# An mLSTM mix whose row maxima come from a matmul, and expert results that are stored and gathered

## The chip, the cores and the metric

The kernel runs on one core of one Trainium2 chip. The metric is the device time of one execution in microseconds (us), the median of the runs shown.

## What is computed

Two layers over x (8 sequences of 256 positions, 512 wide). The first layer (cross attention, then a mixture of 64 experts) and the dense part of the last feed-forward are not touched. The change is in the second layer: in the mLSTM (16 heads of 32) and in the last mixture of 8 experts, of which each token uses 2.

```python
log_f_cum = jnp.concatenate([zeros, jnp.cumsum(log_f, axis=2)], axis=2)
log_D = jnp.where(ltr, fg_mat[:, :, 1:, 1:], -jnp.inf) + ig.T        # one value per pair of positions (s, t), t <= s
max_log_D = jnp.max(log_D, axis=-1, keepdims=True)
D = jnp.exp(log_D - max_log_D)
C = einsum('bhsd,bhtd->bhst', qh, kh) / sqrt(dh) * D
normalizer = jnp.maximum(jnp.abs(C.sum(-1, keepdims=True)), jnp.exp(-max_log_D))
h = einsum('bhst,bhtd->bhsd', C / (normalizer + EPS), vh)
hn = (h - mean(h)) * rsqrt(var(h) + EPS) * ln_scale                  # over the 32 of a head
x  = x + tanh(g_xattn[1]) * hn
...
moe_out = _rms(sum over the 2 experts of w_e * expert_e(x), rn_post2)
x  = x + tanh(g_ffn[1]) * _rms(dense_out + moe_out, rn_post)
```

The exponent for head h splits in two: a part that depends on t alone (a column, used as a bias) and minus the running maximum M that depends on s alone (a row of 256).

## The kernel before

The program is a row of blocks. Each block gives every engine its own instruction list, semaphores order them, and a block ends with a barrier of all engines. P = 128, C = 256 positions, T = 512, SW = C + P = 384, DH = 32, NH = 16, NT = 16 row tiles of 128 tokens, B = 8 sequences (a "batch" below is one sequence).

**gates** makes the gate values, and in its last lines the running maxima; SyncE (SP) stores nM = -M, one row of 256 for each of 128 pairs of batch and head (L1845).

**mix** does eight batches, the middle four in a loop of two. For one batch: SP loads q and k as stacks of three bands of 32 partitions each (six DMAs of 512 KB, L2049), then nM spread over all 128 partitions (2 MB, L2055, and 1 MB, L2056), then the context (512 KB, L2059). GpSimd (POOL) copies the context into `va`, where each head's 32 values get a 33rd of one (L2023), and sets the upper triangle of all 16 heads' rows to -1e30 (two operations of 2048 elements, L2030). ScalarE (ACT) takes the exponential of a head in two pieces, 256 and 128 wide, with the column as bias (L2112, L2113). TensorE (PE) makes the scores of two heads ahead (L2075: two matmuls of 256 columns for a head, fp32r), VectorE (DVE) multiplies scores by exponentials into `Cm` (L2192, 384 wide), and PE uses `Cm` as the stationary operand, 128 by 128, and 33 columns of `va` as the moving one, in three f32 matmuls a head (L2089 to L2091). The 33rd column gives the row sum. DVE copies the results in halves (L2129) and finishes the previous batch in 17 steps set between the products (`FINISH_AT`, L2143 to L2182): divide, take the mean away, square, sum, root on ACT (L2117, each with a load of a function table), scale, add to the residual, statistics. Four slots each exist for scores, exponentials and products.

**experts_resident** runs 39 blocks of 128 rows: POOL gathers rows (L2575), PE turns them, multiplies, and DVE copies the result out of PSUM (L2737). POOL adds it by an indirect, accumulating DMA to one of two arrays `y0`, `y1` in DRAM (L2585), each waiting for the one before on the same array. SP loads the weights of all experts, then three post scales and the dense result `d` (L2622, L2623).

**combine** is a block of its own: SP loads `y0` in eight DMAs of two tiles (L2814), POOL adds `y1` to it by eight accumulating DMAs (L2821), ACT and DVE normalise, add the dense result, normalise again, in groups of two tiles (L2843 to L2890), and POOL adds each finished tile to the output in DRAM (L2828).

Of the kernel before, what the change touches and what calls it, by code (L numbers as in the profile page):

```python
# [14 lines left out]
P = 128  # L15
# [1718 lines left out]
def gates(nc, io, X, K, S, mean, rstd, acol, en):  # L1734
# [3 lines left out]
    with ExitStack() as ctx:  # L1738
# [19 lines left out]
        nM = r.sb("nM", [P, C])  # L1758
        ps_q = r.ps("ps_q", [P, 2, 512])
# [25 lines left out]
        nM_stored = r.sem("nM_stored")  # L1785
# [34 lines left out]
        def _(sp):  # L1820
# [23 lines left out]
            sp.wait_ge(rows_ready, 1)  # L1844
            sp.dma_start(S["nm"], nM[:]).then_inc(nM_stored, 16)  # L1845
            for u in range(4):
                sp.wait_ge(kept[u], 32 * NT // 4)
            sp.wait_ge(nM_stored, 16)
# [59 lines left out]
        def _(dve):  # L1908
# [45 lines left out]
            c(nc.vector.tensor_tensor(mx[:], Fc[:], M[:], ALU.add))  # L1954
            c(nc.vector.tensor_scalar(nM[:], M[:], -1.0, None, ALU.mult))
            dve.sem_inc(rows_ready, 1)
# [4 lines left out]
def mix(nc, io, X, K, S, acol, en):  # L1961

    gate = K["gate"]
    with ExitStack() as ctx:
        r = Room(nc, ctx, "mx")
        lnb = r.sb("lnb", [P, T])
        cx = r.sb("cx", [P, CT, T])
        qs = r.sb("qs", [3 * DH, 2, NH, C])
        ks = r.sb("ks", [3 * DH, 2, NH, C])
        va = r.sb("va", [P, 2, CT, NH * HW])  # L1970
        D0 = r.sb("D0", [P, 2, NH, SW])
        D = r.sb("D", [P, 4, SW])
        Cm = r.sb("C", [P, 4, SW])
        hr = r.sb("hr", [P, 2, CT, NH, HW])
# [3 lines left out]
        st = r.sb("st", [P, CT * NH])  # L1978
        rs = r.sb("rs", [P, CT * NH])
        ps_s = r.ps("ps_s", [P, 4, 512])  # L1980
        ps_h = r.ps("ps_h", [P, 2, CT, 512])
        made = r.sem("made")
        ln_in = r.sem("ln_in")
        q_in = [r.sem(f"q_in{u}") for u in range(2)]
        c_in = r.sem("c_in")
        spread = [r.sem(f"spread{u}") for u in range(2)]
        masked = r.sem("masked")
        va_ready = r.sem("va_ready")
        scored = r.sem("scored")
        d_ready = r.sem("d_ready")  # L1990
        c_ready = r.sem("c_ready")
        mixed = r.sem("mixed")
        h_copied = r.sem("h_copied")
        var_ready = r.sem("var_ready")
        root = r.sem("root")
        df = r.sem("df")
# [15 lines left out]

        @block.gpsimd
        def _(pool):
            nc.gpsimd.memset(va[:], 1.0).then_inc(made, 1)
            pool.wait_ge(made, 1)

            def batch(n, g, u):
                pool.wait_ge(c_in, 16 * n + 16)
                if past(n, 2):  # L2020
                    pool.wait_ge(mixed, NH * n - NH)
                pool.sem_inc(apart, 1)
                nc.gpsimd.tensor_copy(va[:, u, :, :].rearrange("p c (h w) -> p c h w", w=HW)[:, :, :, 0:DH],  # L2023
                                      cx[:].rearrange("p c (h d) -> p c h d", d=DH)).then_inc(va_ready, 1)

                pool.wait_ge(spread[u], 32 * g + 32)
                pool.sem_inc(apart, 1)
                for lo in (0, C):
                    v = D0[:, u, :, lo:lo + P]
                    last = nc.gpsimd.affine_select(out=v, in_=v, compare_op=ALU.is_ge, fill=MASKED, base=0,  # L2030
                                                   pattern=[[0, NH], [1, P]], channel_multiplier=-1)
                last.then_inc(masked, 1)

            batches(pool, batch)

        @block.sync
        def _(sp):
            sp.dma_start(lnb[:], row_of(io["l1_ln_scale"])).then_inc(ln_in, 16)
            vc = io["ctx"].rearrange("b (c p) t -> b p c t", p=P)
            rows = S["nm"].rearrange("(b a h) s -> b a (h s)", b=B, a=1)  # L2040

            def batch(n, g, u):
                if past(n, 2):
                    sp.wait_ge(scored, NH * n - NH)
                x = S["xT"][n]
                for k, (q, c) in enumerate(((0, 0), (1, 0), (0, 1))):
                    for j, (dst, part) in enumerate(((qs, q), (ks, c))):
                        v = x[part, HC * j:HC * j + HC].rearrange("c (h d) s -> d (c h) s", d=DH)
                        sp.dma_start(dst[DH * k:DH * k + DH, u, :, :], v).then_inc(q_in[u], 16)  # L2049
                if past(n, 2):  # L2050
                    sp.wait_ge(d_ready, NH * n - NH)
                    sp.sem_inc(apart, 1)

                v = rows[n].broadcast_to([P, NH * C]).rearrange("p (h s) -> p h s", h=NH)
                sp.dma_start(D0[:, u, :, 0:C], v).then_inc(spread[u], 16)  # L2055
                sp.dma_start(D0[:, u, :, C:SW], v[:, :, P:C]).then_inc(spread[u], 16)  # L2056
                if past(n, 1):
                    sp.wait_ge(va_ready, n)
                sp.dma_start(cx[:], vc[n]).then_inc(c_in, 16)  # L2059

            batches(sp, batch)

        @block.tensor
        def _(pe):
            def scores(n, g, u, pair):
                if pair == 0:
                    pe.wait_ge(q_in[u], 96 * g + 96)
                heads = (2 * pair, 2 * pair + 1)
                if past(n, 1) or pair >= 2:
                    pe.wait_ge(c_ready, NH * n + 2 * pair - 2)  # L2070
                for h in heads:


                    for lo, t in ((P, P), (0, 0)):
                        last = nc.tensor.matmul(ps_s[:, h % 4, lo:lo + C], ks[:, u, h, t:t + P].bitcast(F32R),  # L2075
                                                qs[:, u, h, :].bitcast(F32R), start=True, stop=True)
                last.then_inc(scored, 2)

            def values(n, g, u, pair):
                if pair == 0:  # L2080
                    pe.wait_ge(va_ready, n + 1)
                if pair % 4 == 0 and past(n, 1):
                    pe.wait_ge(h_copied, 2 * n - 1 + pair // 4)
                for h in (2 * pair, 2 * pair + 1):
                    pe.wait_ge(c_ready, NH * n + h + 1)
                    at = slice((h % 8) * HW, (h % 8) * HW + HW)
                    v = [va[:, u, ct, h * HW:h * HW + HW] for ct in range(CT)]
                    out, c = ps_h[:, h // 8], Cm[:, h % 4, :]
                    nc.tensor.matmul(out[:, 0, at], c[:, 0:P], v[0], start=True, stop=True)  # L2089
                    nc.tensor.matmul(out[:, 1, at], c[:, P:C], v[0], start=True, stop=False)  # L2090
                    nc.tensor.matmul(out[:, 1, at], c[:, C:SW], v[1], start=False, stop=True).then_inc(mixed, 1)  # L2091

            def batch(n, g, u):
                for pair in range(NH // 2):
                    if pair + 1 < NH // 2:
                        scores(n, g, u, pair + 1)
                    elif not (isinstance(n, int) and n == B - 1):
                        scores(n + 1, g + u, 1 - u, 0)
                    values(n, g, u, pair)

            scores(0, 0, 0, 0)
            batches(pe, batch)

        @block.scalar
# [873 lines left out]
```

## Time and profile before

| | us |
|---|---|
| median of 3 runs | 2596.61 (2596.04 to 2605.47) |
| profiled execution, its own time | 2587.33 |
| span in that profile | 2585.6 |
| gates and mix, to the last statistics | about 1234 to 1634 |
| experts, from the block's first load | 2256 to 2505 |
| combine, to the end | to 2585.6 |

| engine | busy us | share |
|---|---|---|
| PE | 2003.2 | 77% |
| DVE | 1221.6 | 47% |
| ACT | 828.6 | 32% |
| POOL | 1028.0 | 40% |

A row of a timeline names the engine, the line of the kernel, the operation, what it writes and reads, and the idle time ahead of it in brackets with what ended it. Durations of pipelined operations overlap, so the cost of one in a stream is the distance of two starts. The granted clock of TensorE is 1.00 at 2.4 GHz and 0.50 at 1.2 GHz. `SPq`, `ACTq` are the queues that issue DMAs.

### The profile page before, as it was taken

Reading aid. Unit: us, or ns where it says so; the run is one execution under the profiler, and the core shown is the slowest. Engines: PE = TensorE matmul, PEld = TensorE weight load, DVE = VectorE, ACT = ScalarE, POOL = GpSimd, SP = SyncE. Lnnn points to the kernel's source line nnn. Section 1 sums busy time; section 2 is a strip of 40 time slices with the busy share of each in tenths; the row PEclk is TensorE's granted clock in tenths of the full one; section 3 lists DMA queues with packets and bytes.
Section 4 is the critical chain, followed back from the end, with each engine's and each line's share of the span. In section 5 each row is a group of like instructions: output and inputs, shape, how many; then the busy total and the mean of one; then the engine's idle time right before and its main releaser. Section 6 shows DMA issues by size and latency. Waiting matters only on the chain. (4 is left out here: it accounts for less than half of the span.)

```text
span 2585.6 us, 32105 instructions
## 1 busy us (share of the span) xinstructions
PE 2003.2 (77%) x8408; PEld 1298.1 (50%) x8408; DVE 1221.6 (47%) x2331; ACT 828.6 (32%) x1522; POOL 1028.0 (40%) x1016
## 2 busy tenths in 40 slices
PE   4859999995430999994565999649999999799960
PEld 2412223231320555552565899648787878645430
DVE  6977888882651111123422777833433333211225
ACT  1116666663000222220013445123333333234314
POOL 2322333332676445544431122254445444334533
PEclk9969999997555999997555555569999999999985
DMA  4453344440115999997679995593101000194549
GB/s 152 162 115 70 89 91 92 91 86 27 34 44 194 284 304 305 309 308 208 186 202 230 232 239 121 177 346 140 50 0 49 0 17 0 39 332 82 94 80 177
DMA packets 287889, 372.19 MB, mean 144 GB/s; under 512 B 40676, under 2 KB 188612, under 8 KB 287812
## 3 DMA queue, kind: packets, MB, share of 16 engines
q1 hardware_dynamic: 240292, 295.38, 40.3%
q0 software_dynamic: 34720, 63.34, 12.0%
q10 hardware_dynamic: 12800, 12.58, 1.4%
q8 instruction: 32, 0.52, 0.1%
q14 instruction: 45, 0.37, 0.1%
HBM read 265.67 MB, written 105.56 MB: 144 GB/s over the span
## 5 line engine op out<-in xcount | busy, mean ns | idle before, releaser
L797 DVE TENSOR_REDUCE sm_negm<-sm_ps_m 128x1 f32<-128x512 f32 x512 | 329.5, 688 | 81.0 <-PE sm_ps_m L692 79.0
L770 ACT ACTIVATE sm_P<-sm_ps_s 128x1024 f32<-128x1024 f32 x256 | 248.3, 1021 | 145.4 <-PE sm_ps_s L701 144.0
L2465 POOL TENSOR_TENSOR dn_wp<-dn_w,dn_wm 128x1024 fp32r<-128x1024 f32 x64 | 154.0, 2407 | 244.4 <-DVE dn_wm L2406 244.4
L692 PE MATMUL sm_ps_m<-sm_K,sm_Q 105*128 105x512 bf16 x512 | 182.7, 400 | 39.9 <-DMA sm_K<-scr_mk 22.5
L2350 PE MATMUL dn_ps_g<-dn_dT,dn_wp 128*128 128x512 f32 x768 | 186.8, 392 | 28.1 <-POOL dn_wp L2465 27.9
L2336 PE MATMUL dn_ps_o<-dn_wdp,dn_hp 128*128 128x512 f32 x768 | 184.9, 390 | 5.8 <-DVE dn_hp L2426 5.8
L2420 DVE TENSOR_TENSOR dn_h<-dn_g,dn_ps_u 128x512 f32<-128x512 f32 x64 | 44.0, 688 | 305.3 <-ACT dn_g L2382 305.3
L2350 PE MATMUL dn_ps_u<-dn_dT,dn_wp 128*128 128x512 f32 x768 | 184.5, 389 | 0.0
L1580 PE MATMUL m0e_ps_g<-m0e_wgu,m0e_xeT 128*128 128x384 f32 x512 | 176.6, 488 | 0.0
L2350 PEld LDWEIGHTS dn_ps_g<-dn_dT,dn_wp 128*128 128x128 f32 x768 | 145.2, 190 | 59.8 <-issue 27.8
L2336 PEld LDWEIGHTS dn_ps_o<-dn_wdp,dn_hp 128*128 128x128 f32 x768 | 143.8, 188 | 37.1 <-issue 6.9
L701 PE MATMUL sm_ps_s<-sm_Q,sm_K 108*128 108x512 bf16 x512 | 154.5, 384 | 7.1 <-DMA sm_Q<-scr_mx 6.5
L2350 PEld LDWEIGHTS dn_ps_u<-dn_dT,dn_wp 128*128 128x128 f32 x768 | 144.1, 188 | 30.0
L1511 POOL DMA_INDIRECT scr_y<-m0e_oe,m0e_idx x64 | 101.3, 1582 | 132.9 <-DVE m0e_oe L1656 72.4
L932 POOL DMA_INDIRECT scr_table<-r_pair,r_rowi x128 | 127.2, 994 | 57.8 <-issue 38.9
L1647 DVE SCALAR_TENSOR_TENSOR m0e_h<-m0e_ps_g,m0e_tab,m0e_sg 128x192 f32<-128x192 f32 x64 | 26.8, 418 | 250.8 <-ACT m0e_sg L1625 250.8
L2648 PE MATMUL f1e_ps_g<-f1e_wgu,f1e_xeT 128*128 x312 | 143.1, 602 | 1.3 <-SPq L2608 1.3
L713 PE MATMUL sm_ps_o<-sm_P,sm_Vg 128*32 128x512 f32 x1024 | 137.0, 607 | 0.7 <-ACT sm_P L770 0.7
L692 PEld LDWEIGHTS sm_ps_m<-sm_K,sm_Q 105*128 105x128 bf16 x512 | 49.4, 98 | 171.3 <-DVE sm_negm L797 78.0
L2192 DVE SCALAR_TENSOR_TENSOR mx_C<-mx_ps_s,mx_D 128x384 f32<-128x384 f32 x128 | 69.8, 551 | 107.8 <-ACT mx_D L2113 59.3
L1599 PE MATMUL m0e_ps_d<-m0e_wdn,m0e_hT 96*128 96x512 f32 x256 | 120.3, 593 | 0.0
L1580 PEld LDWEIGHTS m0e_ps_g<-m0e_wgu,m0e_xeT 128*128 128x128 f32 x512 | 93.5, 193 | 51.9 <-issue 1.1
(342 smaller groups left out, 3789.2 us busy)
## 6 DMA issues: line engine op xcount, KB each, us to landing
m0e_wgu<-in_L_ffn_wg SPq DMA_DIRECT2D x64, 384.0 KB, 6.6
m0e_wgu<-in_L_ffn_wu SPq DMA_DIRECT2D x64, 384.0 KB, 7.8
m0e_wdn<-in_L_ffn_wd SPq DMA_DIRECT2D x64, 384.0 KB, 6.3
mx_D<-scr_nm SPq DMA_DIRECT2D x8, 2048.0 KB, 19.1
sm_Q<-scr_qs SPq DMA_DIRECT2D x192, 64.0 KB
sm_K<-scr_ks SPq DMA_DIRECT2D x192, 64.0 KB
mx_qs<-scr_xT SPq DMA_DIRECT2D x24, 512.0 KB
mx_ks<-scr_xT SPq DMA_DIRECT2D x24, 512.0 KB
```

The costliest lines, as they stand in the source:

```text
L692: nc.tensor.matmul(ps_m[:, bank(place(k)), :], Q[0:MAXROW, u, h, t * P:t * P + P], Kk[0:MAXROW, u, h, :], start=True, stop=True).then_inc( ...
L701: last = nc.tensor.matmul(ps_s[:, hp, h, :], Kk[0:NROW, w, 2 * hp + h, s * P:s * P + P], Q[0:NROW, w, 2 * hp + h, :], start=True, stop=True)
L713: last = nc.tensor.matmul(ps_o[32 * h:32 * h + 32, :], Vg[:, w % 2, s, h, :], Pe[:, 2 * (s % 2) + h // 2, h % 2, :], start=(s == 0), stop= ...
L770: nc.scalar.activation(Pe[:, 2 * (s % 2) + hp, :, :], ps_s[:, hp, :, :], ACT.Exp)\
L797: nc.vector.tensor_reduce(negm[:, u % 2, k:k + 1], ps_m[:, bank(place(k)), :], AX.X, ALU.max, negate=True).then_inc(m_read, 1)
L932: pool.indirect_dma_start(out=S["table0"].rearrange("c b w -> (c b) w"), out_offset=bass.IndirectOffsetOnAxis(ap=rowi[:, u % 2, k:k + 1], ...
L1580: last = nc.tensor.matmul(ps_g[:, u % 2, 0:2 * I], xeT[:, u % 2, c * P:c * P + P], wgu[:, u, :, c * I:c * I + I], start=(c == 0), stop=(c ...
L1599: last = nc.tensor.matmul(ps_d[:, u % 2, :], hT[:, u % 2, c * P:c * P + P], wdn[:, u, c, :], start=(c == 0), stop=(c == 1))
L2336: ins = nc.tensor.matmul(ps_o[:, t, :], hp[:, u, a, t * P:t * P + P], wdp[:, u, b, :], start=(first and j == 0), stop=(last and j == 2))
L2350: ins = nc.tensor.matmul(ps[:, u, :], wp[:, u, a, j, c, :], dT[:, q % 2, b, c, :].bitcast(F32R), start=(c == 0 and k == 0), stop=(c == HC ...
L2465: nc.gpsimd.tensor_tensor(wp[:, u, 1], w[:, :, :, bass.ds(P * ic, P)], wm[:], ALU.subtract)\
L2648: last = nc.tensor.matmul(ps_g[:, n % 2, 0:2 * I], xeT[:, n % 2, c * P:c * P + P], wgu[:, e, :, c * I:c * I + I].rearrange("p a k i -> p ( ...
```

## The change

In **gates**, DVE cuts nM into three bf16 parts (four operations of 256 elements), and SP stores these, 3 by 128 rows of 256, in place of nM. The column copy and its exponential come after them in DVE's order.

In **mix**:

- SP loads the three parts of a batch (24 KB), the q stacks (three DMAs) and the context. ACT issues the three DMAs of the k stacks, for the next batch behind its exponentials of head 1. The two spread loads are gone, and so is `va`.
- PE spreads the maxima: one matmul of 512 columns (bf16, K = 3, a stationary of ones) for two heads into PSUM (`exponents`, two banks). ACT reads its exponentials from there, into eight slots. POOL sets the upper triangle to zero on the exponentials, for two heads at a time (two operations of 256 elements). Scores have two banks.
- The products are now the moving operand. For four heads, PE runs `values` (stationary: 32 columns of the context, output to a strip of 32 partitions, 256 and 128 columns for each head, f32) and `denominators` (the same with a stationary of 32 columns of which one is ones). ACT copies the values (256 wide), PE turns them back by two transposes for four heads; once a batch ACT copies the denominators and PE turns them.
- DVE finishes in 13 steps, of which four are 1024 wide. The square moves to ACT, the product with scale and gate and the sum with the residual to POOL (`weigh`, `add`, two batches later), and the division is left to the root.

In the experts, the result of a block is stored by SP into its own place of a new array `o`; four of the stores are issued ahead of the load of `d`. The clearing of `y0` and `y1` stays. When all are stored, POOL gathers for each of 16 tiles the first expert's rows and then adds the second's by a gather that accumulates (32 indirect DMAs). The work of `combine` is in the same block; its additions to the output are issued behind all gathers.

```diff
@@ mix, gpsimd
+            def mask(n, h):
+                pool.wait_ge(d_exped, NH * n + h + 2)
+                for lo in (0, C):
+                    v = D[:, h % (2 * HG):h % (2 * HG) + 2, lo:lo + P]
+                    last = nc.gpsimd.affine_select(out=v, in_=v, compare_op=ALU.is_ge, fill=0.0, base=0,
+                                                   pattern=[[0, 2], [1, P]], channel_multiplier=-1)
+                last.then_inc(d_ready, 2)
+            def batch(n, g, u):
+                for h in range(0, NH, 2):
+                    mask(n, h)
+                    if past(n, 2) and h == 0:
+                        weigh(n - 2)
+                    elif past(n, 2) and h == 2:
+                        add(n - 2)
@@ mix, tensor
+            def exponents(n, u, h):
+                if past(n, 1) or h >= 4:
+                    pe.wait_ge(d_exped, NH * n + h - 2)
+                nc.tensor.matmul(ps_d[:, h // 2 % 2, :], ones[:], rm[:, u, h:h + 2, :].rearrange("p h s -> p (h s)"),
+                                 start=True, stop=True).then_inc(d_summed, 1)
+            def scores(n, u, h):
+                if past(n, 1) or h >= 2:
+                    pe.wait_ge(c_ready, NH * n + h - 1)
...
+            def columns(n, u, j, out, stationary, first, last_group):
+                for ct, (lo, hi, at) in enumerate(((0, C, 0), (P, C, C))):
+                    for i in range(HG):
+                        h = HG * j + i
+                        last = nc.tensor.matmul(out[DH * i:DH * i + DH, lo:hi], stationary(ct, i, h),
+                                                Cm[:, h % (2 * HG), at:at + hi - lo], ...)
+            def batch(n, g, u):
+                for h in range(NH):
+                    j, i = h // HG, h % HG
+                    if h % 2 == 0 and h + 2 < NH:
+                        exponents(n, u, h + 2)
...
+                    scores(n, u, h)
+                    if past(n, 1) or j > 0:
+                        back = earlier(n, g, u, j)
+                        if i == 1:
+                            values(*back)
+                        elif i == 2:
+                            denominators(*back)
+                        elif i == 3:
+                            turn(*back)
@@ mix, scalar
+                    nc.scalar.activation(d[:, 0:C], v, ACT.Exp, bias=acol[:, 0, 0, bass.ds(bh, 1)])
+                    nc.scalar.activation(d[:, C:SW], v[:, P:C], ACT.Exp, bias=acol[:, 0, 1, bass.ds(bh, 1)])\
+                      .then_inc(d_exped, 1)
+                    if past(n, 1) or j > 0:
+                        if i == 2:
+                            copy_values(*back)
+                        elif i == 3 and j == 0:
+                            copy_denominators(n - 1)
+                    if h == 1 and past(n, 1) and not (isinstance(n, int) and n == B - 1):
+                        act.wait_ge(scored, NH * n)
+                        load_stack(act, ks, 1 - u, n + 1, (0, 0, 1), 1, k_in)
+FINISH = 13
+FINISH_AT = {4: (0,), 5: (1, 2), 6: (3,), 7: (4, 5), 10: (6, 7), 11: (8, 9), 13: (10, 11), 14: (12,)}
+SQUARE_AT, ROOT_AT = 8, 12
@@ experts_resident, gpsimd
+            def pick(k, half):
+                for i in tiles(k):
+                    pool.indirect_dma_start(out=m[:, i, :], out_offset=None, in_=S["o"].rearrange("p b t -> (p b) t"),
+                                            in_offset=bass.IndirectOffsetOnAxis(ap=rowi[:, i, half:half + 1], axis=0),
+                                            compute_op=ALU.add if half else ALU.bypass)\
+                        .then_inc((m_in, m_summed)[half][k], 16)
+            for k in range(NGR + 1):
+                if k < NGR:
+                    pick(k, 0)
+                if k > 0:
+                    pool.wait_ge(m_in[k - 1], 16 * GT)
+                    pick(k - 1, 1)
+            for k in range(NGR):
+                add_to_residual(k)
@@ experts_resident, sync
+            def keep(n):
+                sp.wait_ge(o_ready, n + 1)
+                sp.dma_start(S["o"][:, n, :], oe[:, n % RING, :]).then_inc(kept[n % RING], 16)
+            for n in range(KEEP_FROM):
+                keep(n)
             sp.dma_start(d[:], S["dn"].rearrange("n p t -> p n t")).then_inc(d_in, 16)
+            for n in range(KEEP_FROM, blocks):
+                keep(n)
@@ experts_resident, vector (results)
-                    dve.wait_ge(added[n % 2], 16 * ((n - RING) // 2 + 1))
+                    dve.wait_ge(kept[n % RING], 16 * (n // RING))
```

## Rows read from the trace of the kernel before

**Rows 1.** Two windows, in us; the first line names the columns

```profile
core 0: us, PE busy (x) PEld busy (x) DVE busy (x) ACT busy (x) POOL busy (x), PEclk, DMA share, GB/s
120.00:164.00 44.00, 25.39 (x73) 13.75 (x72) 36.46 (x58) 6.93 (x11) 15.05 (x13) 0.85 0.37 125
1400.00:1500.00 100.00, 93.95 (x439) 93.36 (x438) 68.53 (x111) 45.47 (x109) 19.60 (x11) 0.50 1.01 229
```

**Rows 2.** Timeline of PE, two heads of a batch: start, duration, instruction

```profile
1451.60 1.20 PE L2075 MATMUL mx_ps_s<-mx_qs,mx_ks 96*128 96x256 f32 x4
...
1455.01 1.20 PE L2075 MATMUL mx_ps_s<-mx_qs,mx_ks 96*128 96x256 f32 x4
```

**Rows 3.** Waits in 1340 to 1640 us: waiter, releaser, total, times, longest

```profile
POOL mx_va L2023 <- DMA mx_cx<-in_ctx: 171.4, 7, 30.3
ACT mx_D L2112 <- POOL mx_D L2030: 90.9, 8, 38.4
```

**Rows 4.** Timeline of SP, first load of the mix; scores of PE by line

```profile
1347.45 0.43 SPq L2049 DMA_DIRECT2D mx_qs<-scr_xT  x1
...
L2075 PE MATMUL mx_ps_s<-mx_qs,mx_ks x256: 415/415/582, 1367.7 to 1614.4; 96*128 96x256 f32 x128
```

**Rows 5.** Timelines of ACT and DVE: exponentials of one head, products, a reduction

```profile
1384.57 0.51 ACT L2112 ACTIVATE mx_D<-mx_D,ml_acol 128x256 f32<-128x256 f32 x1 [38.37 <-POOL mx_D L2030]
...
1385.27 0.49 ACT L2112 ACTIVATE mx_D<-mx_D,ml_acol 128x256 f32<-128x256 f32 x1
...
1474.28 1.95 DVE L2192 SCALAR_TENSOR_TENSOR mx_C<-mx_ps_s,mx_D 128x384 f32<-128x384 f32 x4
...
1605.12 1.21 DVE L2157 TENSOR_REDUCE mx_st<-mx_hv 128x32 f32<-128x1024 f32 x1
```

**Rows 6.** Timeline of PE in the attention: four strips, then two full matmuls

```profile
504.92 1.06 PE L713 MATMUL sm_ps_o<-sm_P,sm_Vg 128*32 128x512 f32 x8
505.92 1.98 PE L753 MATMUL sm_ps_m<-sm_O,sm_sel 128*128 128x512 f32 x4
```

**Rows 7.** Groups by line in 1340 to 1640 us: busy, mean ns of one

```profile
L2030 POOL TENSOR_SCALAR_AFFINE_SELECT mx_D<-mx_D 128x2048 f32<-128x2048 f32 x16 | 38.6, 2433 | 0.0
...
L2117 ACT ACT_TABLE_LOAD x7 | 9.0, 1283 | 0.1
```

**Rows 8.** Timelines of POOL and ACT: a wide subtraction; a DMA issued by ACT

```profile
1741.21 2.39 POOL L2465 TENSOR_TENSOR dn_wp<-dn_w,dn_wm 128x1024 fp32r<-128x1024 f32 x1 [4.53 <-DVE dn_wm L2406]
...
62.43 0.50 ACTq L302 DMA_DIRECT2D scr_ks<-pj_parts  x1
```

**Rows 9.** Timeline of DVE: last product of the mix, last statistics

```profile
1616.49 0.55 DVE L2192 SCALAR_TENSOR_TENSOR mx_C<-mx_ps_s,mx_D 128x384 f32<-128x384 f32 x1
...
1632.73 1.42 DVE L2182 BATCH_NORM_STATS2 bn<-residual 128x6 f32<-128x512 f32 x2
```

**Rows 10.** Timelines of SP and DVE around the fifth expert result

```profile
2302.95 0.56 SPq L2623 DMA_DIRECT2D fo_d<-scr_dn  x1
...
2307.87 0.69 DVE L2737 COPY f1e_oe<-f1e_ps_d 128x512 f32<-128x512 f32 x1 [1.05 <-PE f1e_ps_d L2668]
```

**Rows 11.** Timeline of POOL: a table scatter, a result scatter

```profile
1703.04 0.97 POOL L2448 DMA_INDIRECT scr_table<-pair,rowi  x1 [0.30 <-issue]
...
2291.82 1.59 POOL L2585 DMA_INDIRECT scr_y<-f1e_oe,f1e_idx  x1 [2.15 <-DVE f1e_oe L2737]
```

**Rows 12.** Timelines of DVE, ACT and POOL at the end

```profile
2501.13 0.69 DVE L2737 COPY f1e_oe<-f1e_ps_d 128x512 f32<-128x512 f32 x1 [1.02 <-PE f1e_ps_d L2668]
...
2530.64 0.63 ACT L2843 ACTIVATE fn_junk<-fn_m 128x512 f32<-128x512 f32 x1 [32.56 <-DMA fn_m<-scr_y]
...
2574.73 1.72 POOL L2828 DMA_DIRECT2D out<-fo_d  x2 [0.34 <-DVE fo_d L2890]
```

**Rows 13.** DMA issues of the whole run: KB each, median us to landing

```profile
scr_xg<-r_xn SPq DMA_DIRECT2D x32, 256.0 KB, 2.3
...
scr_y<-f1e_oe,f1e_idx POOLq DMA_INDIRECT x39, 4.7
```

More of the change, by code:

```diff
@@ L2044, in batch @@
                     sp.wait_ge(scored, NH * n - NH)
[L2045 to L2049, printed above, removed]
+                    sp.sem_inc(apart, 1)
+                load_stack(sp, qs, u, n, (0, 1, 0), 0, q_in)
@@ L2064, in _ @@
         def _(pe):
[L2065 to L2091, printed above, removed]
@@ L2093, in batch @@
-            def batch(n, g, u):
[L2094 to L2101, printed above, removed]
+            pe.wait_ge(made, 3)
+            def exponents(n, u, h):
[3 more added lines that the diff above has]
+                                 start=True, stop=True).then_inc(d_summed, 1)
@@ new lines, in turn @@
+            def turn(n, g, u, j):
+                pe.wait_ge(v_copied, G4 * n + j + 1)
+                if j == 0 and past(n, 1):
+                    pe.wait_ge(h_read, n)
+                for ct in range(CT):
+                    last = nc.tensor.transpose(ps_t[:, ct, P * j:P * j + P], hT[:, j % 2, ct * P:ct * P + P], ident[:])
+                last.then_inc(turned, 1)
+                if j == G4 - 1:
+                    pe.wait_ge(den_copied, n + 1)
+                    for ct in range(CT):
+                        last = nc.tensor.transpose(ps_n[:, 1, ct * P:ct * P + P], dT[:, ct * P:ct * P + P], ident[:])
+                    last.then_inc(den_turned, 1)
@@ L2102, in _, with copy_values @@
+            pe.wait_ge(r_in[0], 16)
+            exponents(0, 0, 0)
             batches(pe, batch)
+            last = (B - 1, B // 2 - 1, 1, G4 - 1)
+            values(*last)
+            denominators(*last)
+            turn(*last)
         @block.scalar
         def _(act):
+            for n in range(2):
+                load_stack(act, ks, n, n, (0, 0, 1), 1, k_in)
+            def copy_values(n, g, u, j):
+                act.wait_ge(valued, G4 * n + j + 1)
+                if past(n, 1) or j >= 2:
+                    act.wait_ge(turned, G4 * n + j - 1)
+                nc.scalar.activation(hT[:, j % 2, :], ps_v[:, 0:C], ACT.Copy).then_inc(v_copied, 1)
@@ L2551, in experts_resident, with tiles, groups @@
         block = r.block()
+        def tiles(k):
+            return range(GT * k, GT * k + GT)
+        def groups(*stages):
+            for k in range(NGR + len(stages) - 1):
+                for s, stage in enumerate(stages):
+                    if 0 <= k - s < NGR:
+                        stage(k - s)
         def schedule(*stages):
```

493 lines of the change are left out of this document (263 added, 230 removed).

## The prediction, made before the changed kernel ran

> **What bounds the kernel now.** I read the windows first, to find the stage and its clock, then the timelines inside it, then the waits. Around the mix PE is busy 93.95 of 100 us at a granted clock of 0.50, and the DMA engines' share is 1.01 in the same stretch [rows 1]. So two things are full at once. On the timeline two heads take 3.41 us of PE from one group of scores to the next, 1.71 a head [rows 2], 27.3 a batch. A batch takes more. The first scores start at 1367.7 and the last product of DVE at 1616.49 [rows 4, 9]; with the first exponential at 1384.57 [rows 5], the eight batches have 232 us, 29.0 each. The missing 1.7 stand in the waits: at each batch ACT waits for POOL's mask (90.9 us, 38.4 of them once), which waits in turn for the context that SP loads behind 3 MB of spread rows (171.4) [rows 3]. The start is long for the same reason: the first load is issued at 1347.45, its six stacks are there at 1367.7, and the exponentials begin 17 us later [rows 4, 5]. At the very end the last expert result is copied at 2501.13, the first square of the sum runs at 2530.64, and the last additions to the output are issued at 2574.73 [rows 12]: 29 us of transport, then 44 of arithmetic in eight groups.
>
> **The mix, engine by engine.** ACT: a head's two exponentials are 0.70 us apart from the next head's [rows 5], 11.2 for 16. Reading them from PSUM instead of SBUF I take at the same price. Added are four copies of 256 columns at 0.51 (the duration of the exponential of that size), one more for the denominators, a square of 1024 columns at no more than DVE's 1.21 [rows 5], and three DMA issues at 0.50 [rows 8]. The two table loads of 1.28 stay [rows 7]. Sum 19.2.
>
> DVE: 16 products at 1.95/4 = 0.49, four wide operations at 1.21 [rows 5], statistics 1.42 [rows 9], ten small ones, some 2.5: 16.5. Three wide operations, a copy of the halves and the sum with the residual leave it.
>
> POOL: 2048 elements of the mask take 2.43 [rows 7], so 256 take 0.30 by elements and more with a fixed part that no row here separates; between 0.3 and 0.6 I take 0.4, near the first as it is the same operation. 16 are 6.4, and the two wide operations at 2.39 [rows 8] make 11.2.
>
> PE: scores as before, a column in a cycle (256 columns at 1.2 GHz are 0.21; four in 1.20 with the pipeline's length [rows 2]). Values and denominators have their nearest row in the attention: four strips of 512 f32 columns take 1.00 from start to start at full clock, while one matmul over the full width takes half of 1.98 [rows 6]. So four strips cost what one matmul costs. With 384 columns a head that is 0.75 for four heads, eight times a batch: 6.0. Scores 3.4, the 512-column matmuls 8 x 0.21 = 1.7, ten transposes at about 0.1: 12.1 a batch at 2.4 GHz, 24.2 at 1.2. The three f32 matmuls a head that go cost 1.28 each time at 1.2 GHz (1.71 less two times 0.21).
>
> The price includes what a change between strips and full width costs in that stage, once for eight records [rows 6]. The Trainium skill, page "TensorEngine Tiling (Array Packing)", section "Tiling Modes", says that changing the tiling mode drains the engine; here the mode changes four times for four heads. By that rule the values would cost more than my 0.75, and PE, at 12.1 a batch, has room for it.
>
> DMA: the six stacks took 20.3 us from first issue to first use [rows 4], for 3 MB. The spread rows, as many bytes, are gone. What is left is at most that 20.3 and the context behind it, and since the stacks of batch n+1 are asked for when batch n-1 has its scores and are needed when n+1 begins, **a batch can't take less than about 20.3**. Moving three of the six to ACT's queue takes issue time from SP. The page "Trainium Kernel Development and Optimization" of the Trainium skill, section "Key Constraints", says that all queues share the same 16 DMA engines; by this no transfer gets shorter. The sum above doesn't use it.
>
> **The loop between the engines.** No engine's own work exceeds the 20.3, so the order decides. Take four heads. After the product of the pair ahead, PE does one head's scores and the values of the group before (0.21 + 0.75, and hops between engines of 0.1 to 0.2): 1.3. ACT waits for these in the middle of the group, copies (0.5), does the fourth head's exponentials (0.70). POOL masks the pair (0.8), DVE multiplies twice (1.0), hops 0.2: 4.5 us for four heads, 18.0 a batch. On top come the root with its two table loads, 2.8 less some 1.3 that ACT had spare: 1.5. POOL's two wide operations stand at heads 0 and 2 ahead of the next masks, and DVE, then PE's scores wait for them; most of it is beside ACT's work, I take 1.5 of 4.8. The three DMA issues behind head 1 fall into ACT's wait for the values and cost nothing while that wait lasts, else 1.5. The change of batch, 1. **22 a batch**, against 29.0.
>
> **The sum for the mix.** gates: DVE's four added operations put the store and the column copy 2 us later (an estimate: each has a fourth of the elements of an operation of 1.21, so 0.3 and a fixed part). First scores at 1367.7 + 2 = 1369.7, with the exponentials long done, since they need only 24 KB. Eight batches of 22 and 1: last product at 1546.7 instead of 1617.0, a gain of 70.3. Behind it lay 17.1 us to the end of the statistics (1632.73 + 1.42 [rows 9]). Now: values, copy, turn 2, three wide operations of DVE and the square 4.8, small ones and hops 3, root and load 1.5, scaling 1.2, POOL's two 4.8, statistics 1.4, and POOL's work on the batch before, which DVE must await, about 1.7: 20.4. Loss 3.3. **The mix gains 67.**
>
> **The experts.** The 39 blocks stay PE's. The change of place that could hurt is SP's: a result now needs its slot's store, and stores 0 to 3 can be issued only behind the weights and scales, just ahead of 2302.95. The fifth copy ran at 2307.87 [rows 10]; a store of 256 KB lands in 2.3 [rows 13]. It holds by some 2 us. The next four stand behind the 4 MB of `d`, but the first of them is awaited only four results later. So zero, and some 5 if the first comes too late, since PE waits for the copy.
>
> At the end: the last store lands by 2501.8 + 0.4 + 2.3 = 2504.5. Then 16 gathers and 16 accumulating gathers. The nearest rows: 0.97 and 0.30 idle for a plain indirect DMA, 1.59 for an accumulating one [rows 11], so 1.27 and 1.89 in a stream, 50.6 us in all. For the second I take the dearer, because its row is both indirect and adding; the low end is 1.27. It ends at 2555.1, lands 4.7 later [rows 13], and the last group's arithmetic is about 8.9 (two squares, root, scale, add, and again), so 2568.7 against 2574.7: **6 us gained**. By the low end the groups of DVE and ACT decide, 44 us from a first sum at 2517: 14 gained. Eight direct accumulating DMAs and the barrier are what goes.
>
> Together 73: the profiled execution, 2587.33 in its own time, would take 2514. The median of the runs shown lies 9.3 above that, so I forecast 2596.61 - 73 = **2524**.
>
> **Rivals.** (1) TensorE stays at 1.2 GHz. For: 94% of busy time at 0.50 now, so a busy PE alone doesn't bring 1.00. Against: in an earlier stretch with 512-column matmuls PE is busy 25.39 of 44 and has 0.85 [rows 1], and the new matmuls are wide. Then PE needs 24.2 and the loop grows by 1 a group: 25.5 a batch, gain of the whole 45: 2552.
>
> (2) The loops overlap better and only the loads bound it, 20.3 a batch, and the gathers cost 1.27: gain 94, 2502.
>
> (3) **Slower than before.** Scores have two banks, and the exponentials' matmul stands in PE's order behind scores that wait for products. If the four engines hand over one pair at a time, exponentials 1.4, masks 0.8, products 1.0, scores and sums 0.6, hops 0.4 give 4.2 a pair, 33.6 a batch, and ACT's other 6 come on top: 39, so 136 us lost against 22 a batch: 2660. It decides from 31.1 a batch on, where the gain is nothing. Against it: eight slots of exponentials, and the matmul is issued a pair ahead.
>
> (4) The strips don't run side by side, since now two operands of f32 alternate between widths: 24 us of values a batch at full clock, 30 with the rest: a gain of 9 or, with (1), a heavy loss. The four strips in the time of one matmul speak against it [rows 6].
>
> **How the numbers follow.** Forecast 22 a batch (20.8 to 24): 0.50. Rival 1: 0.25; rival 2: 0.12; rival 3: 0.07; rival 4: 0.06. The forecast's bounds give 2508 to 2542; the range takes in rivals 1 and 2 with two us a batch of slack behind the first: 2495 to 2568. A measurement of this kernel can tell 0.5%, 13 us, from no change. Faster by over that: the first three and a little, 0.88; within: 0.04; slower: 0.08.
>
> **What the profile would show.** Right: clock near 1.00 in the mix and starts of the exponentials' matmul of one batch 22 apart; waits of ACT for the values' matmul, once in four heads; first scores near 1370, no wait on spread rows; first square of the sum near 2517. Wrong: 0.50 with PE busy over 90%; SP's or ACT's loads ending PE's idle time at each batch; POOL's masks as DVE's releaser throughout; POOL's gathers over 1.9 apart; DVE waiting for stores near 2308. The forecast falls first with the four strips' price and with the share of POOL's wide work that is hidden.

## The result, and the profile after

| | before | after |
|---|---|---|
| median (5 runs each, same chip) | 2597.17 us | 2580.44 us |
| lowest to highest | 2596.04 to 2605.47 | 2578.55 to 2586.25 |
| profiled execution, its own time | 2587.33 | 2584.08 |

The ratio is 0.9937, 95% interval 0.9921 to 0.9954: 16.7 us faster, where 73 were forecast. 2580 lies outside the range of 2495 to 2568. The two profiled executions differ by 3 us only. The stage ahead of the gates, which nobody touched, took 10 us more in the later one: DVE's first row normalised in the gates starts at 1250.70 before and at 1261.01 after. So the stages are compared from that row on.

The first view is the windows, as in [rows 1]:

```profile
core 0: us, PE busy (x) PEld busy (x) DVE busy (x) ACT busy (x) POOL busy (x), PEclk, DMA share, GB/s
1400.00:1500.00 100.00, 95.14 (x615) 50.03 (x610) 50.93 (x104) 52.54 (x137) 36.32 (x60) 0.52 0.63 124
```

The DMA share fell from 1.01 to 0.63 and PE's weight loads from 93 to 50 us, but PE is as busy as before and its clock is at half. The timeline of PE shows where one group of four heads goes:

```profile
1448.27 0.60 PE L2122 MATMUL mx_ps_d<-mx_rm,mx_ones 3*128 3x512 bf16 x1
1448.81 1.22 PE L2129 MATMUL mx_ps_s<-mx_qs,mx_ks 96*128 96x256 f32 x4
1449.96 1.51 PE L2138 MATMUL mx_ps_v<-mx_C,mx_cx 128*32 128x256 f32 x16
1451.40 0.60 PE L2122 MATMUL mx_ps_d<-mx_rm,mx_ones 3*128 3x512 bf16 x1
1451.93 0.80 PE L2129 MATMUL mx_ps_s<-mx_qs,mx_ks 96*128 96x256 f32 x2
1452.66 1.51 PE L2138 MATMUL mx_ps_n<-mx_C,mx_pick 128*32 128x256 f32 x16
1454.10 0.80 PE L2129 MATMUL mx_ps_s<-mx_qs,mx_ks 96*128 96x256 f32 x2
1454.69 0.63 PE L2163 MATMUL mx_ps_t<-ident,mx_hT 128*128 128x128 f32 x2
1455.25 0.60 PE L2122 MATMUL mx_ps_d<-mx_rm,mx_ones 3*128 3x512 bf16 x1
1455.79 1.22 PE L2129 MATMUL mx_ps_s<-mx_qs,mx_ks 96*128 96x256 f32 x4
```

From one group of scores to the next pass 6.98 us with no idle time in a bracket. Once a batch the turn of the denominators adds 0.42, so PE's own work is 28.4 a batch. The waits of 1340 to 1640 us (waiter, releaser, total, times, longest) beside [rows 3]:

```profile
POOL mx_D L2077 <- ACT mx_D L2235: 166.0, 63, 11.6
DVE mx_C L2332 <- POOL mx_D L2077: 70.2, 29, 3.6
DVE mx_C L2332 <- PE mx_ps_s L2129: 53.5, 46, 16.6
ACT mx_hT L2209 <- PE mx_ps_v L2138: 42.4, 25, 5.1
```

The waits for the spread rows are gone. POOL, DVE and ACT now wait for each other or for PE. SP's timeline gives the distance of two batches, and the rows by line give the start and the products' first and last start, which answer to [rows 4, 5, 9]:

```profile
1360.17 2.41 SPq L2049 DMA_DIRECT2D mx_qs<-scr_xT  x3
...
1463.71 1.39 SPq L2049 DMA_DIRECT2D mx_qs<-scr_xT  x3
...
1493.51 1.40 SPq L2049 DMA_DIRECT2D mx_qs<-scr_xT  x3
```

```profile
L2129 PE MATMUL mx_ps_s<-mx_qs,mx_ks x256: 279/416/584, 1381.3 to 1610.9; 96*128 96x256 f32 x128
L2332 DVE SCALAR_TENSOR_TENSOR mx_C<-mx_ps_s,mx_D x128: 540/557/559, 1382.2 to 1611.3; 128x384 f32<-128x384 f32 x128
```

A batch takes 29.8 us there. **From the first to the last product** it is 229.1 us, against 231.0 before (1385.5 to 1616.5). The rest of the gain is in the start: the first product stands 121.2 us behind the first normalised row, and stood 134.8 behind it, since it no longer waits for 3 MB of spread rows. 13.6 and 1.9 make 15.5, the whole gain of the mix.

The end, timelines of DVE, POOL and SP, against [rows 12]:

```profile
2494.38 0.69 DVE L2948 COPY f1e_oe<-f1e_ps_d 128x512 f32<-128x512 f32 x1 [1.02 <-PE f1e_ps_d L2855]
...
2497.93 0.95 POOL L2754 DMA_INDIRECT f1e_m<-scr_o,rowi  x1 [39.64 <-DMA scr_o<-f1e_oe]
...
2504.88 1.57 POOL L2754 DMA_INDIRECT f1e_m<-scr_o,rowi  x1 [0.30 <-issue]
...
2549.21 11.28 POOL L2762 DMA_DIRECT2D out<-fo_d  x12
...
2564.61 0.85 POOL L2762 DMA_DIRECT2D out<-fo_d  x1 [0.28 <-issue]
```

```profile
out<-fo_d POOLq DMA_DIRECT2D x16, 256.0 KB, 5.8
...
out<-fo_d POOLq DMA_DIRECT2D x16, 256.0 KB, 10.5
```

The last two rows are the issues' view, before and after: KB each and the median time to landing. From the last copy of a result to the last issue passed 74.5 us and pass 70.2, but to the end of the span 84.5 before and 88.0 now: twelve additions leave POOL in one stream, and the sixteen land 10.5 us after issue where they landed in 5.8.

### The profile page after: what moved, and what is told of

Read it like the earlier page. It is cut to its first block and busy times, and to the rows that moved or that the text cites. A ratio compares the mean times of both kernels' runs of the same rounds, so it can differ in the third digit from the quotient of the medians.

```text
span 2582.4 us, 33326 instructions
## 1 busy us (share of the span) xinstructions
PE 2003.6 (78%) x8808; PEld 1196.4 (46%) x8808; DVE 1181.9 (46%) x2320; ACT 840.4 (33%) x1570; POOL 1040.5 (40%) x1123
## 5 line engine op out<-in xcount | busy, mean ns | idle before, releaser
L692 PE MATMUL sm_ps_m<-sm_K,sm_Q 105*128 105x512 bf16 x512 | 182.1, 398 | 39.3 <-DMA sm_K<-scr_mk 22.5
L2332 DVE SCALAR_TENSOR_TENSOR mx_C<-mx_ps_s,mx_D 128x384 f32<-128x384 f32 x128 | 69.3, 554 | 124.0 <-POOL mx_D L2077 70.2
L2077 POOL TENSOR_SCALAR_AFFINE_SELECT mx_D<-mx_D 128x256 f32<-128x256 f32 x128 | 54.9, 453 | 166.1 <-ACT mx_D L2235 166.0
```

Source lines behind the costliest of these rows:

```text
L692: nc.tensor.matmul(ps_m[:, bank(place(k)), :], Q[0:MAXROW, u, h, t * P:t * P + P], Kk[0:MAXROW, u, h, :], start=True, stop=True).then_inc( ...
```

## Experiments

Each ratio is to the kernel before, with its 95% interval; the changed kernel stands at 0.9937. "Products" is the time from the first to the last product in the profiled execution, "batch" the mean distance of five batches by SP's loads, "clock" the granted clock of 1390 to 1560 us.

| run | ratio | products | batch | clock |
|---|---|---|---|---|
| changed kernel | 0.9937 (0.9921 to 0.9954) | 229.1 | 29.4 | 0.52 |
| e1 mix alone | 0.9941 (0.9919 to 0.9962) | 226.6 | | 0.55 |
| e2 experts alone | 1.0005 (0.9988 to 1.0021) | | | |
| e3 fewer sums | 0.9887 (0.9859 to 0.9914) | 213.3 | 27.7 | 0.51 |
| e4 full rows, exponents | 0.9880 (0.9850 to 0.9910) | 203.5 | 26.6 | 0.80 |
| e5 added matmul, 3 rows | 1.0072 (1.0047 to 1.0097) | 266.2 | 34.0 | 0.50 |
| e6 added matmul, 128 rows | 0.9871 (0.9838 to 0.9905) | 208.3 | 27.2 | 0.77 |
| e7 full rows, both | 0.9824 (0.9794 to 0.9855) | 199.5 | 26.3 | 0.85 |
| e8 both, and the matmul | 0.9826 (0.9797 to 0.9854) | 200.2 | 26.3 | 0.87 |
| e9 root on DVE | 0.9916 (0.9901 to 0.9932) | 218.2 | 28.1 | 0.52 |
| e10 e7 and e9 | 0.9795 (0.9779 to 0.9810) | 181.0 | 23.3 | 0.99 |
| e11 e10 and stored sums | 0.9748 (0.9724 to 0.9771) | 181.4 | 23.4 | 0.92 |
| e12 stored sums alone | 0.9894 (0.9879 to 0.9909) | 229.3 | 29.6 | 0.51 |

Kernels with the same mix show how far the clock varies by itself: 0.51, 0.52 and 0.55 (e12, the changed kernel, e1), and 0.92 and 0.99 (e11, e10). Smaller differences than these are not read.

**e1, e2: the two parts apart.** Each kernel has one part of the change.

> The changed gates and mix with the experts and the combination of the kernel before. If the two parts of the change add up, and if the end of the kernel gave and took about as much as the trace shows (4.2 us gained up to the last addition issued, 3.5 lost behind it), this kernel is as fast as the changed one: 2579 to 2584 us, 14 to 17 below the kernel before. If the mix had gained nothing and the 16.7 came from the end, it would stand at 2597.

> The gates and the mix of the kernel before with the stored and gathered expert results. By the traces of both kernels the end gains 0 to 3 us: 2594 to 2597. If the forecast of 6 us held and only the profiled run hid it, 2591 or less. The trace should again show the 16 additions to the output issued in one stream behind the gathers, landing 10 us after issue.

The medians, 2584 and 2599, lie at or just above what was expected. All of the gain is the mix's (0.59%), and storing and gathering the results gives nothing that these runs can tell. Two causes are wanted, then.

**e3: less work for PE.**

```diff
-                columns(n, u, j, ps_n[:, 0, :], ..., j == 0, j == G4 - 1).then_inc(denned, 1)
+                if j == G4 - 1:
+                    columns(n, u, j, ps_n[:, 0, :], ..., True, True).then_inc(denned, 1)
+                else:
+                    pe.sem_inc(apart, 1)
+                    pe.sem_inc(denned, 1)
```

> Leaves out three quarters of the denominators: only the last group of four heads of each batch is summed, so the output is not the reference's. On the path of the mix this takes 3 x 1.44 us of PE a batch away at 1.2 GHz (8 matmuls, two shapes, four strips each), and touches no other engine's work. Theory A, PE at half clock is what bounds the changed mix (27.9 us of work in 29.7 a batch): 25.4 a batch, so 2580 - 8 x 4.3 = 2546 us. Theory B, the hand-over between the four engines sets 7 us for four heads and PE only fills it: no more than 0.3 us a group, 2570 to 2580. In both the clock stays at 0.5, since PE does less.

Between the two: 2566 us, where A gave 2546. 4.3 us of PE work less make a batch 1.7 shorter by the loads and 2.0 by the products. PE is the bound at half clock (A), but the hand-over between the engines stands only some 2 us a batch behind it, which A had left out. The clock stayed at 0.51.

**e4: the same matmuls with more rows.**

```diff
-        rm = r.sb("rm", [3, 2, NH, C], BF16)
-        ones = r.sb("ones", [3, P], BF16)
+        rm = r.sb("rm", [P, 2, NH, C], BF16)      # zeroed once, three rows loaded
+        ones = r.sb("ones", [P, P], BF16)
```

> The matmul of the exponents gets 128 rows instead of 3; the added ones are zeros in the moving operand and ones in the stationary one, so result, columns and PE time of each stay the same, and only the part of the array that works is larger. It costs one memset of 8192 bf16 columns on DVE once, some 2 to 9 us beside the wait for the first loads. Theory C, the granted clock follows how much of the array works, and the mix lies just below what is wanted (it rose twice in the mix for single stretches of 3.4 us): the clock is at 1.00 for much of the mix, a batch takes 22 to 26 us, and the kernel 2520 to 2555. Theory D, the clock doesn't depend on the rows in use, or far more is wanted: 29.7 a batch, 2580 to 2588.

```profile
1390.00:1560.00 170.00, 129.83 (x1150) 78.54 (x1168) 97.47 (x201) 100.46 (x264) 67.76 (x114) 0.80 0.75 146
```

C's mechanism, at less than its size. No instruction and no column is added in the loop, the clock rises from 0.52 to 0.80, and the products take 25.6 us less; but a batch takes 26.6 (22 to 26 expected) and the kernel 2568 (2555 at most). 7 us are given back at the start, where SP waited with its loads for the zeroing: the first product stands 128.3 behind the first normalised row, 121.2 in the changed kernel.

The full rows did one thing more than the expectation says. At the same half clock the exponents' matmul and the four scores behind it took PE 1.69 (1448.27 to 1449.96) in the changed kernel, and here take 1.42:

```profile
1512.89 0.63 PE L2124 MATMUL mx_ps_d<-mx_rm,mx_ones 128*128 128x512 bf16 x1
...
1514.31 1.51 PE L2140 MATMUL mx_ps_v<-mx_C,mx_cx 128*32 128x256 f32 x16
```

That is 0.27 for each of eight matmuls, 2.2 us of PE a batch at half clock. It isn't enough for the 2.8 that the batch lost, as e3 took away 4.3 and gained 1.7 to 2.0; so the clock has a part of its own.

**e5, e6: one more matmul a head, of 3 or of 128 rows.**

```diff
+                nc.tensor.matmul(ps_s[:, h % 2, 0:C], ones[:], fl[0:3, :], start=True, stop=True)   # e6: fl[0:128, :]
                 for lo, t in ((P, P), (0, 0)):
```

> The changed kernel with one more matmul ahead of each head's scores, of 3 rows by 128 columns of weights and 256 bf16 columns of zeros, into the score bank that the scores then overwrite: 16 a batch, work that nobody needs. At 1.2 GHz each costs 0.21 us by its columns and up to 0.29 by the step of a score matmul in the changed trace, 3.4 to 4.6 us of PE a batch. Theory A (PE at half clock bounds the mix): 33 to 34 us a batch, the kernel 27 to 37 us slower than the changed one: 2608 to 2620. Theory B (the hand-over loop bounds it): at most 10 us slower. Theory C (clock by the part of the array that works) expects 0.50 to stay here, since 3 rows hardly count; if columns or busy time counted instead, the clock would rise as in the next run.

> The same as the run before, same count, columns and place, but the added matmul has 128 rows (zeros in the moving operand, ones in the weights). Theory C: the granted clock is at 1.00 for most of the mix; then the added work costs 1.7 us a batch and a batch takes 22 to 25 us, the kernel 2535 to 2560. Theory D (rows don't matter): the same time as the run before, 2608 to 2620.

The windows of 1390 to 1560 us, e5 and then e6:

```profile
1390.00:1560.00 170.00, 169.76 (x971) 81.67 (x970) 76.69 (x154) 77.56 (x202) 53.03 (x88) 0.50 0.56 110
```

```profile
1390.00:1560.00 170.00, 140.40 (x1221) 77.86 (x1220) 98.31 (x203) 99.57 (x259) 70.08 (x114) 0.77 0.67 131
```

The two kernels have the same instructions, the same columns and the same place; only the rows of the added matmul differ, so these set the clock. With 3 rows PE is busy in all but 0.2 us of 170 and is granted 0.50; with 128 it is granted 0.77, and the kernel is 2.0% faster than with 3, and faster than without the added work. The Trainium skill, page "TensorE: Matmul & The Clock Gate", section "What's actually happening", says that the clock is set by how busy PE has been recently. The busy time of this profile doesn't give it: e5 is the busier of the two and has the lower clock, so here the measurement decides. e6's time, 2565, lies 5 us above what C gave.

The 2.0% are not the clock's alone. Here is the same stretch of PE, from the exponents' matmul to the values, in e5 and then in e6, both at 0.50 and without a wait:

```profile
1447.82 0.60 PE L2124 MATMUL mx_ps_d<-mx_rm,mx_ones 3*128 3x512 bf16 x1
1448.21 0.42 PE L2130 MATMUL mx_ps_s<-mx_fl,mx_ones 3*128 3x256 bf16 x1
1448.56 0.80 PE L2132 MATMUL mx_ps_s<-mx_qs,mx_ks 96*128 96x256 f32 x2
...
1450.33 1.51 PE L2141 MATMUL mx_ps_v<-mx_C,mx_cx 128*32 128x256 f32 x16
```

```profile
1448.18 0.60 PE L2124 MATMUL mx_ps_d<-mx_rm,mx_ones 3*128 3x512 bf16 x1
1448.71 0.39 PE L2130 MATMUL mx_ps_s<-mx_fl,mx_ones 128*128 128x256 bf16 x1
1448.76 0.78 PE L2132 MATMUL mx_ps_s<-mx_qs,mx_ks 96*128 96x256 f32 x2
...
1450.13 1.51 PE L2141 MATMUL mx_ps_v<-mx_C,mx_cx 128*32 128x256 f32 x16
```

It takes 2.51 with 3 rows, 1.95 with 128 and 1.69 without the two added matmuls: the scores start 0.35 behind a 3-row matmul and 0.05 behind a 128-row one. A whole group with the denominators' turn takes 7.41 in the changed kernel, 7.72 in e6 (1420.03 to 1427.75), and in e5 8.77 (8.35 from 1448.56 to 1456.91, and the turn). So 1.05 a group, 4.2 of the 6.8 us a batch between the two kernels, are PE's own price at half clock; the 2.6 left are an estimate of what the clock gave, as the waits changed too. And one question stays open: full rows make more of the array work, and they also let the matmuls follow each other closer. Which of the two the clock answers to, no run here separates.

e5 also shows that PE is the bound at half clock (A). Its added work is 0.34 a matmul, 5.5 us a batch; 4.6 land in the time and the rest fills what PE had waited.

**e7, e8: more of the same.** e7 zero-fills rows 96 to 127 of q and k as well and issues the q stacks ahead of the zeroing; e8 adds e6's matmul to it.

> No added instruction in the loop: the exponents' matmul with 128 rows instead of 3, and the scores' with 128 instead of 96, zeros in the added ones. The zeroing is put beside the loads (the q stacks are issued ahead of it), so the start costs nothing this time. Theory C: the 0.74 to 0.85 that the exponents' rows alone gave rises to 0.85 to 0.95, a batch takes 24 to 26 us, the kernel 2545 to 2560. Theory D: 2566 to 2570 less some 5 for the start.

> Both: full rows for exponents and scores, and the added matmul of 128 rows by 256 columns ahead of each head's scores. Theory C: 1.00 from the first batch to the last, so what is left is the loop between the engines, 22 to 24 us a batch, the kernel 2530 to 2545; if that is also what the run with the added matmul alone shows, the clock was all. If the batch stays above 26 us at 1.00, the loop (POOL's mask, two score banks) is as much of the missing gain as the clock.

e7 is where C said for the clock and the time, 2552, with a batch at 26.3 just above its 26. e8, at 2555 outside its 2530 to 2545, gains nothing on it: the clock isn't all. Its timelines of ACT and PE show what is left. ACT's copies of the values, one for four heads, in a batch at full clock:

```profile
1399.25 0.38 ACT L2222 ACTIVATE mx_hT<-mx_ps_v 128x256 f32<-128x256 f32 x1 [0.30 <-PE mx_ps_v L2149]
...
1403.74 0.38 ACT L2222 ACTIVATE mx_hT<-mx_ps_v 128x256 f32<-128x256 f32 x1 [0.78 <-PE mx_ps_v L2149]
...
1409.53 0.38 ACT L2222 ACTIVATE mx_hT<-mx_ps_v 128x256 f32<-128x256 f32 x1 [0.23 <-PE mx_ps_v L2149]
...
1411.18 1.28 ACT L2236 ACT_TABLE_LOAD   x1
...
1414.29 0.23 ACT L2236 ACTIVATE mx_rs<-mx_vs 128x32 f32<-128x32 f32 x1 [1.83 <-DVE mx_vs L2316]
1414.54 1.28 ACT L2247 ACT_TABLE_LOAD   x1
...
1416.71 0.58 PE L2132 MATMUL mx_ps_d<-mx_rm,mx_ones 128*128 128x512 bf16 x1 [1.40 <-ACT mx_D L2248]
...
1417.06 0.40 ACT L2222 ACTIVATE mx_hT<-mx_ps_v 128x256 f32<-128x256 f32 x1
```

Four heads take 4.5 us, 5.8 where DVE finishes the batch before in their midst, and 7.5 with the root: ACT does next to nothing for the 4.6 us from the first table load to the end of the second, PE runs dry, and the matmul behind the gap takes 0.58 instead of 0.38, at half clock again.

**e9, e10: the root taken from ACT.** DVE makes it by a first guess from the bits and three Newton steps.

```diff
-                    ins = nc.vector.reciprocal(rs[:], rs[:])          # behind ACT's square root
+                    ins = nc.vector.tensor_scalar(rs[:].bitcast(I32), vs[:].bitcast(I32), -0.5, 1597463007.0,
+                                                  ALU.mult, ALU.add)
+                elif k < 20 and k % 3 == 2: ...                       # st = -0.5 rs rs
+                elif k < 20 and k % 3 == 0: ...                       # st = st vs
+                elif k < 20: ...                                      # rs = (st + 1.5) rs
```

> The changed kernel with the inverse square root taken from ACT: DVE makes it from the bits of the number and three Newton steps, 10 operations on 32 columns of about 0.19 us each, and ACT's two table loads (1.28 each), its root and its wait for DVE go. Theory A (PE at half clock bounds the mix, 27.9 of 29.7 us a batch): no more than the 1.5 us a batch in which PE waits can be won, so 0 to 12 us below the changed kernel, ratio to the kernel before 0.989 to 0.994. Theory B (the hand-over bounds it): the 3 us that the group with the root lasts longer go, 25 us less, ratio 0.984.

> The full rows for exponents and scores together with the root on DVE. In the run with the full rows a group of four heads takes 4.5 us at full clock, 5.8 where DVE finishes the batch before, and 7.5 with the root, behind whose two table loads PE idles and the clock falls to 0.5 for the next 7 to 10 us. If this stall is what ends the full clock, the granted clock in the mix is above 0.95 and a batch takes 21.5 to 23.5 us instead of 26.3: 22 to 38 us below that run, ratio to the kernel before 0.968 to 0.974. If the clock falls for another reason, at each batch as before, the gain is only that of the stall, 1 to 2 us a batch: ratio 0.977 to 0.980.

```profile
1390.00:1560.00 170.00, 120.35 (x1287) 71.11 (x1303) 122.51 (x295) 93.83 (x271) 72.20 (x127) 0.99 0.68 132
```

Alone (e9) it gains 5 us by the ratios, whose intervals overlap, and 11 in the products: within A's 0 to 12. PE is then busy 168 of 170 us at 0.52 and has nothing left to give. With the full rows (e10) the clock stays at 0.99, a batch takes 23.3 and the products 181.0. Clock and batch are as expected, the ratio is not: 0.9795 instead of 0.968 to 0.974. Of the profiled executions e10's is 16 us below e7's and its products 18.5; by the ratios it is 7.5. The executions of e10 lie 2534 to 2549, and the stages ahead of the mix alone move by 10 us from one to the next, so four of them don't settle which.

**e11, e12: the end.** The additions go. SP loads the residual into the slot of a summed tile, DVE adds it, SP stores.

```diff
-            for k in range(NGR):
-                add_to_residual(k)                                    # POOL, accumulating
+            def load(k): ...   sp.dma_start(m[:, i, :], out[i])       # behind summed
+            def store(k): ...  sp.dma_start(out[i], d[:, i, :])       # behind added
+                    nc.vector.tensor_tensor(d[:, i, :], d[:, i, :], m[:, i, :], ALU.add).then_inc(added, 1)
```

> The run before with another end: the residual is loaded into the slot of each gathered tile once that is summed, DVE adds it (0.64 a tile), and SP stores the result, so the 16 additions to the output issued by POOL behind its gathers go. In the changed kernel they are issued from 2549.2 to 2565.5 and the last packet moves at 2575.3, 25 us behind the last gather. Here the last group's arithmetic ends some 12 us behind the last gather's issue and its two stores take 2 to 3: 8 to 11 us less than the run before. If the extra 2 x 0.64 a group and the wait for the loads hold DVE beyond the 6.35 us that POOL needs for a group's gathers, some 3 to 5 of it are given back.

> The changed kernel with the new end alone, the mix untouched: 8 to 11 us below the changed kernel, ratio to the kernel before 0.989 to 0.991, by the same working as in the run before. If the time behind the last gather is set by something else than the additions (the barrier at the end, the arithmetic of the last group), less than 3.

The end of e12, timelines of POOL, SP and DVE (span 2571.0):

```profile
2546.87 1.66 POOL L2756 DMA_INDIRECT f1e_m<-scr_o,rowi  x1 [0.30 <-issue]
...
2561.63 6.28 SPq L2814 DMA_DIRECT2D out<-fo_d  x6
...
2566.26 1.29 DVE L3010 TENSOR_TENSOR fo_d<-fo_d,f1e_m 128x512 f32<-128x512 f32 x2
```

From the end of the last gather's issue to the end of the span: 32.6 us in the changed kernel (2549.8 to 2582.4), 22.5 here. 0.9894 against 0.9937 is 11 us, the upper end of what was expected; on top of e10 it is 12 by the ratios and 5 by the medians (2543 and 2538). The end with the additions was what took the experts' gain. e12 changes their queue, their kind and their place in the order at once, so which of these counted isn't separated. **e11 has all three and is the fastest: 2.5% below the kernel before, 1.9% below the changed one, by the ratios.**

## Why the prediction was wrong

**The step that failed** is "clock near 1.00 in the mix". It was argued from an earlier stretch with 512-column matmuls at 0.85, "and the new matmuls are wide". Width in columns is not what was missing: the exponents' matmuls use 3 rows, and e5 beside e6 shows that 3-row matmuls don't raise the clock where 128-row ones do. At 0.52 the 22 us a batch became 29.4 to 29.8. With the clock mended and the root's stall gone (e10) they were 23.3, and the products take 181 us where the forecast, 1369.7 to 1546.7, had 177. So 48 us of the missing 52 in the products came back with these two changes; the part of the rows in it is the clock's and, by up to 2.2 a batch at half clock (e4), that of PE's own work.

**Rival 1** named the mechanism, with a chance of 0.25, and its own term was mis-sized: 24.2 us of PE a batch at 1.2 GHz measured 28.4. By the group above: four heads' scores 1.15, 0.73 and 0.59, so 9.9 a batch instead of 6.8; exponents 0.53 instead of 0.43; two transposes 0.56 instead of 0.4, with the denominators' 0.42 once. I had taken 0.21 for 256 columns at half clock, by division; a row of the trace before held the better price (four in 1.20 [rows 2]), and the group above has 0.29 (four in 1.15). With 1.0 to 1.4 of waits that is 29.4 to 29.8 and not 25.5.

**Right in the mix:** values and sums for four heads take 1.44 at half clock (1449.96 to 1451.40), forecast 0.75 at full clock and so 1.5; rival 4 falls. By the rule of the Trainium skill (page "TensorEngine Tiling (Array Packing)", section "Tiling Modes"), that a change of mode drains the engine, the strips would have cost more than that; the trace shows no such cost on them. On the 3-row matmuls it does show a cost, 0.27 each at half clock (e4); whether that is a drain isn't shown, and the forecast had no term for it. POOL's select takes 453 ns (0.4 forecast). The group of four at full clock is 4.5, as worked out. What came on top in that batch of e8 is 6.6 (24.6 from SP's loads at 1396.87 to those at 1421.46), where 4 were forecast: the group with the root alone is 3.0 longer, forecast 1.5. The first load comes 99.2 behind the first normalised row, 96.8 before: 2.4 for the gates' added operations, 2 forecast. The scores start 21.2 behind the first load (20.3 forecast). The tail, feared to lose 3.3, lost nothing: 17.6 from the last product to the last statistics, 17.7 before.

**Halving the loads** and taking work from DVE brought nothing to the steady state, since PE was as full after as before: 27.3 us a batch of its own work before, 28.4 after. The three f32 matmuls a head that went were paid back by values, sums, exponents and transposes.

**The experts:** 6 us forecast, 0 measured (e2). The prices were right: 32 gathers from 2497.93 to 2549.78, 51.9 for 50.6, and DVE waited 1.9 us in all for a store. The step that failed is the one that isn't there: the 16 additions were costed by the arithmetic of the last group alone, as if each went out when its tile was ready. POOL issues them behind all gathers, 3 MB in 11 us, and the DMA engines' share is then over 1:

```profile
2550.00:2560.00 10.00, 0.00 (x0) 0.00 (x0) 8.11 (x18) 5.77 (x20) 10.00 (x12) 0.50 1.06 176
2560.00:2570.00 10.00, 0.00 (x0) 0.00 (x0) 3.34 (x7) 1.66 (x6) 3.92 (x5) 0.50 1.13 201
```

In the second of these windows of the changed kernel DVE and ACT are nearly done, and the transfers are what is late.

**Faster by over 0.5%** had 0.88 and came, by 0.63% (0.46 to 0.79); the time lies 12 us above the range, because rival 1's 2552 was its support on that side.

## What to carry to other kernels

Before a forecast counts on TensorE's full clock, read the granted clock beside the shape of the matmuls, rows as well as columns: in this mix 3-row matmuls kept PE busy at 1.2 GHz, and filling the idle rows with zeros cost PE nothing, made it quicker at half clock, and gave 0.6 to 1.1%. Where work is moved from one engine's list to the end of another's, cost the transfers that pile up behind it, not only the issue. A small stall of one engine (two table loads) can cost more than itself when the clock falls behind it.

## What the runs showed of the hardware that was not expected

- The granted clock rose from 0.50 to 0.77 for the same count of matmuls and columns when their rows went from 3 to 128, although the added rows of the moving operand were zeros (e5, e6). How much of the array has to work for 2.4 GHz, or whether it is the closer sequence of the matmuls that counts, these runs don't say.
- The rows of a matmul also change PE's price. At half clock one of 3 rows and 256 columns added 0.34 us to a group (e5) and one of 128 rows 0.08 (e6: 7.72 less 7.41, for four); score matmuls in a stream cost 0.29.
- ACT's first six DMA issues held the engine for 10.76 us; three later took 1.45:

```profile
1359.41 10.76 ACTq L2049 DMA_DIRECT2D mx_ks<-scr_xT  x6
1370.22 0.47 ACT L2234 ACTIVATE mx_D<-mx_ps_d,ml_acol 128x256 f32<-128x256 f32 x1 [13.44 <-issue]
```

  It cost nothing here, since the scores start only at 1381.3.
- Sixteen accumulating DMAs of 256 KB landed in 5.8 us (median) when issued in twos, and in 10.5 with twelve of them in one stream; with the experts' part alone (e2) they landed in 10.1.
